# Recommendation head on one core: one tile at a time in straight code instead of pairs of tiles in loops

## The chip, the cores and the metric

The kernel runs on one core of a Trainium2 chip. The metric is device time in microseconds (us) of one execution. Three runs of the kernel before took 92.36, 91.6 and 91.91 us, median 91.91. The profile belongs to an execution of its own, which took 91.44 us; its span from the first to the last instruction is 89.5 us, so 1.94 us lie around the span.

## The reference

For each of 2048 pairs (user, item) the reference looks up a user row and an item row of 32 numbers each, runs the 64 numbers through two dense layers of 128 with bias and relu, and feeds a head with 1250 outputs. The head's input is the one-hot vector of the item beside the 128 hidden numbers:

```python
users, items = interactions[:, 0], interactions[:, 1]
all_embed = concatenate([users_emb_w[users], items_emb_w[items]], axis=1)   # 2048 x 64
h = relu(all_embed @ w1.T + b1)                                             # 2048 x 128
h = relu(h @ w2.T + b2)                                                     # 2048 x 128
cross = one_hot(items, 1250)
return sigmoid(concatenate([cross, h], axis=1) @ w_head.T + b_head)         # 2048 x 1250
```

All of it is fp32. The product with the one-hot vector is a row of the head's weights, so the kernels gather that row along with the item's embedding.

## The kernel before, in words

The 2048 pairs are cut into 16 tiles of 128 pairs, one pair per partition. A tile's slot in `rows` holds 64 embedding numbers and then 1250 logits, which the gather fills with the one-hot part of the product. Two tiles make a group (J = 2), eight groups in all.

- **POOL** issues two indirect gathers per tile: 5128 bytes per pair from the item table (line 173) and 128 bytes per pair from the user table (line 177). From the fifth tile on it first waits until the tile four places earlier has landed.
- **DVE** splits a group's embeddings into a rounded part and a rest (`split_embeddings`, lines 216 and 218), copies the transposed embeddings out of PSUM (`copy_embT`, 222), makes the rest of the second hidden layer (`split_h2`, 228) and adds a tile's head product to its logits (`add_rows`, 235; the last tile in three pieces, 279). `add_bias` (238) adds the bias to the logits of three tiles.
- **PE** transposes a group (353), runs layer 1 as two products of rounded numbers (358, 359), layer 2 in fp32 (363: one product of 256 columns is two instructions), and per tile the head: passes of three matmuls each (512, 512 and 226 columns) for rounded times rounded, rounded times rest, rest times rounded, and in the loop a fourth that adds the bias (377). The last tile's head is done piece by piece (387).
- **ACT** does relu of layer 1 (298), relu of layer 2 twice, once rounded and once full (302, 303), and the sigmoid of a tile's logits in place (309).
- **SP** loads small weights, then waits for each tile's sigmoid and issues its output of 640 KB (149), the last tile's in three pieces (154).

Each engine runs its own list in order and waits on semaphores. Prologue and end are written out; the groups between run in a `Fori` on PE, DVE, ACT and SP. PE's order in a group g is: head of its first tile, layer 2 of group g+1, transpose of group g+2, head of its second tile, layer 1 of group g+2. Bias parts for PE are made on DVE from a two-row copy of the bias (201, 203), and a full bias tile for `add_bias` by six PE products at the start (405) and a copy on ACT (294).

Of the kernel before, what the change touches and what calls it, by code (L numbers as in the profile page):

```python
# [5 lines left out]
P = 128  # L6
BANK = 512
J = 2
# [9 lines left out]
def rec_head_kernel(nc, pairs, user_rows, item_rows, w1T, b1, w2T, b2, w_hiddenT, b_head, out):  # L18

# [18 lines left out]
    GROUPS = TILES // J  # L38
    GP = J * P
    chunks = [(c, min(BANK, N - c)) for c in range(0, N, BANK)]  # L40
    BANKS = len(chunks)
    assert B % (P * J) == 0 and H1 == P and H2 == P and 2 * K1 == P and item_rows.shape[1] == ITEM_ROW

    assert GROUPS % 2 == 0 and GROUPS >= 6 and IN_FLIGHT == 2 * J

    pairs_v = pairs.rearrange("(p t) c -> p (t c)", p=P)
    out_v = out.rearrange("(p t) n -> p (t n)", p=P)

    with ExitStack() as ctx:
# [9 lines left out]

# [3 lines left out]

        w1T_f = sb("w1T_f", [2 * K1, H1], F32)
        w1T_hi = sb("w1T_hi", [2 * K1, H1], F32R)
        w1T_lo = sb("w1T_lo", [2 * K1, H1], F32R)
# [7 lines left out]
        bias_f = sb("bias_f", [2, N], F32)  # L76
        bias_hi = sb("bias_hi", [2, N], F32R)
        bias_parts = sb("bias_parts", [P, N], F32R)
        bias_sel = sb("bias_sel", [P, P], F32R)

        bias_all = sb("bias_all", [P, N], F32)
        ones = sb("ones", [1, P], F32)
        minus_on_lo = sb("minus_on_lo", [2, 1], F32)
        warm = sb("warm", [P, 1], F32)

        emb = sb("emb", [P, J * 2 * K1], F32)
        embT = sb("embT", [2 * K1, GP], F32R)
        h1T = sb("h1T", [H1, GP], F32)
        h2T_f = sb("h2T_f", [H2, GP], F32)
        h2T_hi = sb("h2T_hi", [H2, GP], F32R)  # L90
        h2T_lo = sb("h2T_lo", [H2, GP], F32R)

        acc = [psum(f"acc{s}", [P, BANKS * BANK], F32) for s in range(J)]
        ps_in = psum("ps_in", [P, BANK], F32)
        ps_l2 = psum("ps_l2", [P, BANK], F32)
# [7 lines left out]
        s_rows = [sem(f"s_rows{i}") for i in range(IN_FLIGHT)]  # L103
# [3 lines left out]
        s_w1_parts = sem("s_w1_parts")  # L107
        s_hid_hi = sem("s_hid_hi")
        s_hid_lo = sem("s_hid_lo")
        s_bias_parts = sem("s_bias_parts")  # L110
        s_bias_spread = sem("s_bias_spread")
        s_bias_all = sem("s_bias_all")
        s_biased = sem("s_biased")
        s_emb_hi = sem("s_emb_hi")
        s_emb = sem("s_emb")
# [4 lines left out]
        s_l2 = sem("s_l2")  # L120
        s_h2 = sem("s_h2")
        s_h2_lo = sem("s_h2_lo")
        s_acc_free = sem("s_acc_free")
        s_acc = sem("s_acc")
        s_prob = sem("s_prob")
# [5 lines left out]
        def logits(t):  # L131
            return rows[:, bass.ds(t * ROW + K1, N)]

        def last_logits(c, n):
            at = (TILES - 1) * ROW + K1 + c
            return rows[:, at:at + n]
# [3 lines left out]
        @block.sync  # L140
        def _(sp):
            sp.dma_start(idx[:], pairs_v).then_inc(s_idx, 16)
            sp.dma_start(bias_f[:], b_head.rearrange("(a n) -> a n", a=1).to_broadcast((2, N))).then_inc(s_bhead, 16)
            sp.dma_start(w1T_f[0:K1, :], w1T).then_inc(s_w1, 16)
            sp.dma_start(w2T_sb[:], w2T).then_inc(s_w2, 16)
            with sp.Fori(0, TILES - 1) as t:

                sp.wait_ge(s_prob, t + 1)
                sp.dma_start(out_v[:, bass.ds(t * N, N)], logits(t)).then_inc(s_out, 16)

            for i, (c, n) in enumerate(chunks):
                sp.wait_ge(s_last_prob, i + 1)
                at = (TILES - 1) * N + c
                sp.dma_start(out_v[:, at:at + n], last_logits(c, n)).then_inc(s_out, 16)

            sp.wait_ge(s_out, 16 * (TILES - 1 + BANKS))

        @block.gpsimd
        def _(pool):
# [4 lines left out]

            pool.wait_ge(s_idx, 16)

            for t in range(TILES):
                landed = s_rows[t % IN_FLIGHT]

                if t >= IN_FLIGHT:  # L170
                    pool.wait_ge(landed, 32 * (t // IN_FLIGHT))
# [4 lines left out]
                ).then_inc(landed, 16)  # L176
# [3 lines left out]
                ).then_inc(landed, 16)  # L180

        @block.vector
        def _(dve):
            nc.vector.memset(ones[:], 1.0).then_inc(s_const, 1)
            nc.vector.memset(warm[:], 0.0).then_inc(s_const, 1)
            nc.vector.memset(minus_on_lo[:], -1.0).then_inc(s_const, 1)
            nc.vector.memset(bias_sel[:].bitcast(F32), 0.0).then_inc(s_const, 1)

            nc.vector.memset(bias_parts[:].bitcast(F32), 0.0).then_inc(s_acc_free, 1)
            dve.wait_ge(s_const, 4)  # L190
            nc.vector.memset(minus_on_lo[0:1, :], 0.0).then_inc(s_const, 1)
            nc.vector.memset(bias_sel[0:2, :].bitcast(F32), 1.0).then_inc(s_const, 1)
            dve.wait_ge(s_w1, 32)
            nc.vector.tensor_copy(w1T_hi[:], w1T_f[:]).then_inc(s_w1_parts, 1)
            dve.wait_ge(s_w1_parts, 1)
            nc.vector.tensor_tensor(w1T_lo[:], w1T_f[:], w1T_hi[:].bitcast(F32), ALU.subtract).then_inc(s_w1_parts, 1)

            dve.wait_ge(s_bhead, 16)
            dve.wait_ge(s_const, 6)
            dve.wait_ge(s_acc_free, 1)  # L200
            nc.vector.tensor_copy(bias_hi[:], bias_f[:]).then_inc(s_bias_parts, 1)
            dve.wait_ge(s_bias_parts, 1)
            nc.vector.scalar_tensor_tensor(
                out=bias_parts[0:2, :], in0=bias_hi[:].bitcast(F32), scalar=minus_on_lo[:], in1=bias_f[:],
                op0=ALU.mult, op1=ALU.add).then_inc(s_bias_parts, 1)
# [4 lines left out]
            def split_embeddings(g, first, nth):  # L210

                for j in range(J):
                    dve.wait_ge(s_rows[first + j], nth * 32)
                tiles = rows[:, bass.ds(g * J * ROW, J * ROW)].rearrange("p (j r) -> p j r", j=J)[:, :, 0:K1]
                parts = emb[:].rearrange("p (j s k) -> p j s k", j=J, s=2)
                nc.vector.tensor_copy(parts[:, :, 0, :].bitcast(F32R), tiles).then_inc(s_emb_hi, 1)  # L216
                dve.wait_ge(s_emb_hi, g + 1)
                nc.vector.tensor_tensor(parts[:, :, 1, :], tiles, parts[:, :, 0, :], ALU.subtract).then_inc(s_emb, 1)  # L218

            def copy_embT(g):  # L220
                dve.wait_ge(s_xT, g + 1)
                nc.vector.tensor_copy(embT[:], ps_in[:, 0:GP]).then_inc(s_embT, 1)  # L222

            def split_h2(g, j):

                dve.wait_ge(s_h2, g * J + j + 1)
                at = slice(j * P, (j + 1) * P)
                nc.vector.tensor_tensor(h2T_lo[:, at], h2T_f[:, at], h2T_hi[:, at].bitcast(F32),  # L228
                                        ALU.subtract).then_inc(s_h2_lo, 1)

            def add_rows(g, j):
                t = g * J + j

                dve.wait_ge(s_acc, t + 1)
                nc.vector.tensor_tensor(logits(t), acc[j][:, 0:N], logits(t), ALU.add).then_inc(s_acc_free, 1)  # L235

            def add_bias(t):
                nc.vector.tensor_tensor(logits(t), logits(t), bias_all[:], ALU.add).then_inc(s_biased, 1)  # L238

            def step(g, first, nth):  # L240
                split_embeddings(g + 2, first, nth)
                add_rows(g, 0)
                split_h2(g + 1, 0)
                copy_embT(g + 2)
                add_rows(g, 1)
                split_h2(g + 1, 1)

            split_embeddings(0, 0, 1)
            copy_embT(0)
            dve.wait_ge(s_bias_all, 1)  # L250
            add_bias(0)
            split_embeddings(1, J, 1)
            split_h2(0, 0)
            split_h2(0, 1)
            copy_embT(1)
            add_bias(1)
            dve.wait_ge(s_biased, 1)
            add_rows(0, 0)
            split_embeddings(2, 0, 2)

            split_h2(1, 0)
            copy_embT(2)
            dve.wait_ge(s_biased, 2)
            add_rows(0, 1)
            split_h2(1, 1)
            with dve.Fori(0, (GROUPS - 4) // 2) as i:
                step(2 * i + 1, J, i + 2)
                step(2 * i + 2, 0, i + 3)
            step(GROUPS - 3, J, TILES // IN_FLIGHT)
            add_rows(GROUPS - 2, 0)  # L270
            split_h2(GROUPS - 1, 0)
            add_bias(TILES - 1)
            add_rows(GROUPS - 2, 1)
            split_h2(GROUPS - 1, 1)
            add_rows(GROUPS - 1, 0)
            dve.wait_ge(s_biased, J + 1)
            for i, (c, n) in enumerate(chunks):
                dve.wait_ge(s_last_acc, i + 1)
                nc.vector.tensor_tensor(last_logits(c, n), acc[J - 1][:, c:c + n], last_logits(c, n),
                                        ALU.add).then_inc(s_last_sum, 1)  # L280

        @block.scalar
        def _(act):
            act.dma_start(w_hid_f[:], w_hiddenT).then_inc(s_hidden, 16)
            act.dma_start(w1T_f[K1:2 * K1, :], w1T).then_inc(s_w1, 16)
# [3 lines left out]
            act.wait_ge(s_const, 2)  # L289
# [3 lines left out]
            act.wait_ge(s_bias_spread, 1)  # L293
            nc.scalar.activation(bias_all[:], acc[1][:, 0:N], ACT.Copy).then_inc(s_bias_all, 1)

            def relu_1(g):
                act.wait_ge(s_l1, g + 1)
                nc.scalar.activation(h1T[:], ps_in[:, 0:GP], ACT.Relu, bias=b1_sb[:]).then_inc(s_h1, 1)  # L298
# [161 lines left out]
```

## Time and profile before

| What | Value |
|---|---|
| runs | 92.36, 91.6, 91.91 us; median 91.91 |
| profiled execution | 91.44 us, span 89.5 us |
| PE busy | 56.2 us, 63% of the span, 237 matmuls |
| PE weight load busy | 43.1 us, 48% |
| DVE, ACT, POOL busy | 43.0, 36.8 and 35.0 us |
| chain that ended last | PE 41%, another core or an unknown queue 23%, DMA 8%, DVE 7%, issue 6%, ACT 6% |
| HBM | 11.56 MB read, 10.24 MB written |
| DMA queues | gathers (q0) 10.77 MB, outputs and small loads of SP (q1) 10.37 MB, loads of ACT (q10) 0.67 MB |

Engines are PE (matmul), PEld (its weight load), DVE, ACT, POOL and SP; a q behind a name means that engine's instruction queue, or, with a number, a DMA queue. The chain is followed back from the last instruction: each piece is the work, or the wait, that held up the next one. A wait that the profile can't put down to a recorded event stands as "another core or an unknown queue" in the chain and as "remote" in other views. Ends of matmuls are modelled.

### The profile page before, as it was taken

Reading aid. Unit: us, or ns where it says so; the run is one execution under the profiler, and the core shown is the slowest. Engines: PE = TensorE matmul, PEld = TensorE weight load, DVE = VectorE, ACT = ScalarE, POOL = GpSimd, SP = SyncE. Lnnn points to the kernel's source line nnn. Section 1 sums busy time; section 2 is a strip of 40 time slices with the busy share of each in tenths; the row PEclk is TensorE's granted clock in tenths of the full one; section 3 lists DMA queues with packets and bytes.
Section 4 is the critical chain, followed back from the end, with each engine's and each line's share of the span. In section 5 each row is a group of like instructions: output and inputs, shape, how many; then the busy total and the mean of one; then the engine's idle time right before and its main releaser. Section 6 shows DMA issues by size and latency. Waiting matters only on the chain.

```text
span 89.5 us, 934 instructions
## 1 busy us (share of the span) xinstructions
PE 56.2 (63%) x237; PEld 43.1 (48%) x237; DVE 43.0 (48%) x73; ACT 36.8 (41%) x62; POOL 35.0 (39%) x38
## 2 busy tenths in 40 slices
PE   0059414549977729039900079999999999999000
PEld 0033112248856427038600048888888888887000
DVE  5149428056719045010000196575885856998500
ACT  0650501310285404300000268477677877756900
POOL 3378887788777787777871000000000000000000
PEclk9999999999999999955598556999999999999965
DMA  0879539778678999989998104716645567564793
GB/s 16 301 166 259 208 51 287 271 215 241 177 279 171 397 362 414 389 317 418 372 360 315 39 0 189 315 71 286 264 163 230 201 286 286 208 243 161 310 381 133
DMA packets 6294, 21.83 MB, mean 244 GB/s; under 512 B 1298, under 2 KB 1938, under 8 KB 6292
## 3 DMA queue, kind: packets, MB, share of 16 engines
q0 software_dynamic: 2816, 10.77, 37.3%
q1 hardware_dynamic: 2964, 10.37, 28.9%
q10 hardware_dynamic: 512, 0.67, 2.2%
q8 instruction: 1, 0.02, 0.1%
q14 instruction: 1, 0.01, 0.0%
HBM read 11.56 MB, written 10.24 MB: 243 GB/s over the span
## 4 chain that ended last, share of the span: by engine, by line
PE 41%; another core or an unknown queue 23%; DMA 8%; DVE 7%; issue 6%; ACT 6%; POOL 3%; ACTq 1%; DVEq 0%
PE acc L377 32%; DMA rows<-user_rows,idx 5%; PE ps_l L363 4%; DVE rows L235 3%; PE ps_in L353 3%; DMA idx<-pairs 3%; ACT rows L309 3%; POOL rows L173 2%; DVE rows L238 2%; ACT h2T_f L303 1%; POOL rows L177 1%; ACT rows L346 1%; DVE embT L222 1%; PE ps_in L358 1%
## 5 line engine op out<-in xcount | busy, mean ns | idle before, releaser
L235 DVE TENSOR_TENSOR rows<-acc,rows 128x1250 f32 (+1 forms) x15 | 21.9, 1458 | 20.4 <-remote 11.6
L309 ACT ACTIVATE rows<-rows (+1 forms) x15 | 18.7, 1250 | 8.7 <-DVE rows L235 8.7
L177 POOL DMA_INDIRECT rows<-user_rows,idx x16 | 19.0, 1186 | 4.9 <-issue 4.9
L173 POOL DMA_INDIRECT rows<-item_rows,idx x16 | 15.3, 958 | 6.7 <-issue 4.6
L302 ACT ACTIVATE h2T_hi<-ps_l,b_sb 128x128 fp32r<-128x128 f32 x16 | 5.9, 366 | 22.4 <-remote 19.2
L377 PE MATMUL acc<-w_hid_hi,h2T_hi 128*128 128x512 f32 (+1 forms) x45 | 14.0, 427 | 0.0
L377 PE MATMUL acc<-w_hid_lo,h2T_hi 128*128 128x512 f32 (+1 forms) x45 | 12.4, 388 | 0.0
L377 PE MATMUL acc<-w_hid_hi,h2T_lo 128*128 128x512 f32 (+1 forms) x45 | 12.1, 381 | 0.0
L363 PE MATMUL ps_l<-h1T,w2T_sb 128*128 128x256 f32 x16 | 6.0, 464 | 8.1 <-ACT h1T L298 7.3
L377 PE MATMUL acc<-bias_parts,bias_sel 128*128 128x512 f32 (+1 forms) x39 | 10.2, 371 | 0.0
L377 PEld LDWEIGHTS acc<-w_hid_hi,h2T_hi 128*128 128x128 f32 x45 | 8.9, 226 | 1.0
L377 PEld LDWEIGHTS acc<-w_hid_lo,h2T_hi 128*128 128x128 f32 x45 | 8.6, 220 | 1.7
L377 PEld LDWEIGHTS acc<-w_hid_hi,h2T_lo 128*128 128x128 f32 x45 | 8.1, 208 | 1.5
L353 PE MATMUL ps_in<-ident,emb 128*128 128x128 f32 x16 | 4.0, 340 | 7.5 <-DVE emb L218 7.4
L405 PE MATMUL acc<-bias_f,ones 1*128 1x512 f32 (+1 forms) x6 | 4.5, 919 | 5.5 <-issue 5.5
L298 ACT ACTIVATE h1T<-ps_in,b_sb 128x256 f32<-128x256 f32 x8 | 3.8, 474 | 9.9 <-PE ps_in L359 9.9
L377 PEld LDWEIGHTS acc<-bias_parts,bias_sel 128*128 128x128 f32 x39 | 6.7, 200 | 1.3
L353 PEld LDWEIGHTS ps_in<-ident,emb 128*128 128x128 f32 x16 | 2.2, 164 | 10.3 <-DVE emb L218 6.2
L363 PEld LDWEIGHTS ps_l<-h1T,w2T_sb 128*128 128x128 f32 x16 | 2.8, 220 | 9.1 <-ACT h1T L298 7.8
L358 PE MATMUL ps_in<-embT,w1T_hi 128*128 128x256 f32 x8 | 3.1, 389 | 5.5 <-issue 4.9
L216 DVE CAST emb<-rows 128x128 fp32r<-128x128 f32 (+1 forms) x8 | 1.8, 226 | 8.7 <-DMA rows<-user_rows,idx 8.7
L228 DVE TENSOR_TENSOR h2T_lo<-h2T_f,h2T_hi 128x128 fp32r<-128x128 f32 x16 | 4.5, 283 | 3.0 <-ACT h2T_f L303 3.0
(38 smaller groups left out, 43.0 us busy)
## 6 DMA issues: line engine op xcount, KB each, us to landing
probs<-rows SPq DMA_DIRECT2D x15, 625.0 KB
w_hid_f<-w_hiddenT ACTq DMA_DIRECT2D x1, 625.0 KB, 4.4
probs<-rows SPq DMA_DIRECT2D x2, 256.0 KB
rows<-item_rows,idx POOLq DMA_INDIRECT x16
rows<-user_rows,idx POOLq DMA_INDIRECT x16
probs<-rows SPq DMA_DIRECT2D x1, 113.0 KB
w2T_sb<-w2T SPq DMA_DIRECT2D x1, 64.0 KB
w1T_f<-w1T ACTq DMA_DIRECT2D x1, 32.0 KB
```

The lines of the kernel that those rows point to most:

```text
L173: nc.gpsimd.indirect_dma_start(out=rows[:, at + UD:at + ROW], out_offset=None, in_=item_rows, in_offset=bass.IndirectOffsetOnAxis(ap=idx[: ...
L177: nc.gpsimd.indirect_dma_start(out=rows[:, at:at + UD], out_offset=None, in_=user_rows, in_offset=bass.IndirectOffsetOnAxis(ap=idx[:, 2 * ...
L228: nc.vector.tensor_tensor(h2T_lo[:, at], h2T_f[:, at], h2T_hi[:, at].bitcast(F32), ALU.subtract).then_inc(s_h2_lo, 1)
L235: nc.vector.tensor_tensor(logits(t), acc[j][:, 0:N], logits(t), ALU.add).then_inc(s_acc_free, 1)
L298: nc.scalar.activation(h1T[:], ps_in[:, 0:GP], ACT.Relu, bias=b1_sb[:]).then_inc(s_h1, 1)
L302: nc.scalar.activation(h2T_hi[:, at], ps_l2[:, at], ACT.Relu, bias=b2_sb[:])
L309: nc.scalar.activation(logits(t), logits(t), ACT.Sigmoid).then_inc(s_prob, 1)
L353: last = nc.tensor.transpose(ps_in[:, j * P:(j + 1) * P], emb[:, j * P:(j + 1) * P], ident[:])
L358: nc.tensor.matmul(ps_in[:, 0:GP], w1T_hi[:], embT[:], start=True, stop=False)
L363: nc.tensor.matmul(ps_l2[:, 0:GP], w2T_sb[:], h1T[:], start=True, stop=True).then_inc(s_l2, 1)
L377: last = nc.tensor.matmul(acc[j][:, c:c + n], h, w[:, c:c + n], start=(k == 0), stop=(k == len(terms) - 1))
L405: last = nc.tensor.matmul(acc[1][:, c:c + n], ones[:], bias_f[0:1, c:c + n], start=True, stop=True)
```

## The change

Groups and loops are gone; every engine's list is written out for 16 tiles, with constants in its waits. The parts:

- **Transposes.** PE transposes a tile's 64 embedding columns straight from `rows`, in fp32; the split of the embeddings on DVE and the buffer `emb` are gone. Each tile has its own landing semaphore.
- **Layers.** Layer 1 is one fp32 product of 128 columns with `w1T_sb`; layer 2 is fp32 as before but of 128 columns. They stand between the passes of a head: layer 2 of tile t+1 after the bias pass of tile t, the transpose of t+2 after its second pass, layer 1 of t+2 behind its last.
- **Bias.** The bias is loaded as 125 x 10, split on DVE into two 125 x 10 parts, and two DMAs of SP lay these out as two rows of `bias_parts`. PE adds it in every tile, as the first pass. `add_bias`, `bias_all` and the six products at the start are gone.
- **Buffers.** The two parts of the second hidden layer have two slots each; `rows`, the accumulators and the four gathers in flight stay.

```diff
-            with sp.Fori(0, TILES - 1) as t:
-
+            sp.wait_ge(s_const, 3)
+            sp.wait_ge(s_bias_split, 2)
+            for r, part in enumerate((bias_hi, bias_lo)):
+                sp.dma_start(bias_parts[r:r + 1, :].bitcast(F32).rearrange("a (p c) -> a p c", p=BP),
+                             part[:].bitcast(F32)).then_inc(s_bias_row, 16)
+            for t in range(LAST):
                 sp.wait_ge(s_prob, t + 1)
...
+            copy_embT(0)
             copy_embT(1)
...
+            split_h2(0)
+            for t in range(TILES):
+                if t >= 1:
+                    add_rows(t - 1)
+                if t + 1 < TILES:
+                    split_h2(t + 1)
+                if t + 2 < TILES:
+                    copy_embT(t + 2)
...
+            for t in range(TILES):
+                if t + 1 < TILES:
+                    relu_1(t + 1)
+                    relu_2(t + 1)
+                if t >= 1:
+                    sigmoid(t - 1)
...
+            def transpose(t):
+                pe.wait_ge(s_rows[t], 32)
+                nc.tensor.transpose(ps_x[0:K1, 0:P], embedding(t), ident[:]).then_inc(s_xT, 1)
+
+            def layer_1(t):
+                pe.wait_ge(s_embT, t + 1)
+                if t >= 1:
+
+                    pe.wait_ge(s_h2, t)
+                nc.tensor.matmul(ps_h[:, 0:P], w1T_sb[:], embT[:], start=True, stop=True).then_inc(s_l1, 1)
...
+            def head(t):
+                s = t % SLOTS
+                if t >= SLOTS:
+                    pe.wait_ge(s_sum, t - SLOTS + 1)
+                one_pass(t, bias_sel[:], bias_parts, True, False)
+                if t + 1 < TILES:
+                    layer_2(t + 1)
+                pe.wait_ge(s_h2_hi, t + 1)
+                one_pass(t, h2T_hi[s][:], w_hid_hi, False, False)
+                if t + 2 < TILES:
+                    transpose(t + 2)
+                one_pass(t, h2T_hi[s][:], w_hid_lo, False, False)
                 pe.wait_ge(s_h2_lo, t + 1)
...
+                one_pass(t, h2T_lo[s][:], w_hid_hi, False, True).then_inc(s_acc, 1)
+                if t + 2 < TILES:
+                    layer_1(t + 2)
```

`one_pass` is the three matmuls of one pass. The last tile's head is done piece by piece as before, with the bias as a fourth term. Before the first head PE runs transpose, layer 1 and layer 2 of tile 0, then transpose and layer 1 of tile 1, and waits for the bias rows and the parts of the head's weights.

## Rows read from the trace of the kernel before

**Rows 1.** Chain of waits, the whole span: start us, us, what.
```profile
36.62 14.36 another core or an unknown queue
...
59.47 0.44 PE ps_l L363 x2
59.91 0.22 PE ps_in L353 x2
60.13 2.29 PE acc L377 x12
...
81.01 1.47 DVE rows L235
```

**Rows 2.** Timeline, 25 to 54 us: start us, us, engine, line, operation, idle before.
```profile
25.50 0.60 PE L363 MATMUL ps_l<-h1T,w2T_sb 128*128 128x256 f32 x2
...
26.14 0.37 ACT L302 ACTIVATE h2T_hi<-ps_l,b_sb 128x128 fp32r<-128x128 f32 x1 [0.38 <-PE ps_l L363]
...
30.15 0.60 PE L363 MATMUL ps_l<-h1T,w2T_sb 128*128 128x256 f32 x2
...
33.07 0.44 PE L353 MATMUL ps_in<-ident,emb 128*128 128x128 f32 x2 [2.32 <-DVE emb L218]
...
34.86 0.37 ACT L302 ACTIVATE h2T_hi<-ps_l,b_sb 128x128 fp32r<-128x128 f32 x1 [4.79 <-remote]
...
35.06 0.73 PE L377 MATMUL acc<-bias_parts,bias_sel 128*128 128x512 f32 x3
...
39.05 0.42 DVE L222 CAST embT<-ps_in 128x256 fp32r<-128x256 f32 x1 [3.23 <-remote]
...
51.12 1.46 DVE L235 TENSOR_TENSOR rows<-acc,rows 128x1250 f32 x1 [11.65 <-remote]
...
53.64 1.39 PE L377 MATMUL acc<-w_hid_hi,h2T_hi 128*128 128x512 f32 x3
```

**Rows 3.** Stretches of 5 us: busy time per engine, PE clock, DMA share, GB/s.
```profile
25.00:30.00 5.00, 3.84 (x21) 3.11 (x21) 2.19 (x4) 3.56 (x7) 3.78 (x4) 1.00 0.90 264
...
35.00:40.00 5.00, 1.26 (x7) 0.92 (x5) 0.72 (x2) 1.62 (x3) 3.77 (x4) 0.81 1.01 363
...
45.00:50.00 5.00, 0.00 (x0) 0.00 (x0) 0.00 (x0) 0.00 (x0) 1.88 (x2) 0.84 0.82 296
50.00:55.00 5.00, 2.92 (x8) 2.01 (x9) 3.85 (x7) 3.00 (x7) 0.00 (x0) 0.50 0.02 8
```

**Rows 4.** DMA queues, 45 to 48 us and 75 to 80 us: packets, MB, share.
```profile
q0 software_dynamic: 266, 0.99, 95.3%
...
q8 instruction: 1, 0.02, 1.2%
```

**Rows 5.** Timeline of the first half: gather issues and what stands beside them.
```profile
5.21 1.25 ACT L292 ACTIVATE w_hid_hi<-w_hid_f 128x1250 fp32r<-128x1250 f32 x1 [0.85 <-DMA w_hid_f<-w_hiddenT]
...
7.51 3.31 POOL L177 DMA_INDIRECT rows<-user_rows,idx  x1 [0.30 <-issue]
...
8.55 1.44 DVE L207 TENSOR_TENSOR w_hid_lo<-w_hid_f,w_hid_hi 128x1250 fp32r<-128x1250 f32 x1
...
12.38 0.25 DVE L216 CAST emb<-rows 128x128 fp32r<-128x128 f32 x1 [2.38 <-DMA rows<-user_rows,idx]
...
14.87 1.54 POOL L177 DMA_INDIRECT rows<-user_rows,idx  x1 [0.30 <-issue]
...
20.52 1.87 POOL L177 DMA_INDIRECT rows<-user_rows,idx  x1 [0.31 <-issue]
...
25.98 4.65 SPq L149 DMA_DIRECT2D probs<-rows  x2
...
46.40 0.94 POOL L177 DMA_INDIRECT rows<-user_rows,idx  x1 [0.30 <-issue]
```

**Rows 6.** Groups by line and shape: count, busy us, mean ns, idle before.
```profile
L309 ACT ACTIVATE rows<-rows x10 | 12.5, 1249 | 5.3 <-DVE rows L235 5.3
...
L238 DVE TENSOR_TENSOR rows<-rows,bias_all 128x1250 f32<-128x1250 f32 x3 | 4.4, 1452 | 0.0
```

More of the change, by code:

```diff
@@ L7 @@
 BANK = 512
-J = 2
+SLOTS = 2
 IN_FLIGHT = 4
@@ L102, in rec_head_kernel @@
         s_bhead = sem("s_bhead")
-        s_rows = [sem(f"s_rows{i}") for i in range(IN_FLIGHT)]
+        s_rows = [sem(f"s_rows{t}") for t in range(TILES)]
         s_zero = sem("s_zero")
@@ L208, in _ @@
                                     ALU.subtract).then_inc(s_hid_lo, 1)
[L210 to L218, printed above, removed]
@@ L237, in add_bias @@
[L237 to L248, printed above, removed]
-            copy_embT(0)
-            dve.wait_ge(s_bias_all, 1)
@@ L269, in _ @@
[L269 to L276, printed above, removed]
+                nc.vector.tensor_tensor(logits(t), acc[t % SLOTS][:, 0:N], logits(t), ALU.add).then_inc(s_sum, 1)
+            copy_embT(0)
+            copy_embT(1)
+            split_h2(0)
@@ new lines, in relu_2, with sigmoid @@
+            def relu_2(t):
+                act.wait_ge(s_l2, t + 1)
+                nc.scalar.activation(h2T_hi[t % SLOTS][:], ps_h[:, P:2 * P], ACT.Relu,
+                                     bias=b2_sb[:]).then_inc(s_h2_hi, 1)
+                if t >= 1:
+                    act.wait_ge(s_h2_lo, t)
+                nc.scalar.activation(h2T_f[:], ps_h[:, P:2 * P], ACT.Relu, bias=b2_sb[:]).then_inc(s_h2, 1)
+            def sigmoid(t):
+                act.wait_ge(s_sum, t + 1)
+                nc.scalar.activation(logits(t), logits(t), ACT.Sigmoid).then_inc(s_prob, 1)
@@ L404, in _ @@
-            for c, n in chunks:
-                last = nc.tensor.matmul(acc[1][:, c:c + n], ones[:], bias_f[0:1, c:c + n], start=True, stop=True)
-            last.then_inc(s_bias_spread, 1)
             pe.wait_ge(s_ident, 1)
             transpose(0)
-            pe.wait_ge(s_w1_parts, 2)
+            pe.wait_ge(s_w1, 16)
             layer_1(0)
@@ L414, in _ @@
             transpose(1)
+            layer_1(1)
+            pe.wait_ge(s_const, 4)
+            pe.wait_ge(s_bias_row, 32)
             pe.wait_ge(s_hid_lo, 1)
-            pe.wait_ge(s_bias_parts, 2)
-            head(0, 0, False)
-            layer_1(1)
-            head(0, 1, False)
-            layer_2(1)
-            transpose(2)
-            layer_1(2)
-            with pe.Fori(1, GROUPS - 2) as g:
-                step(g, True, True)
-            step(GROUPS - 2, True, False)
-            head(GROUPS - 1, 0, True)
-            last_head()
+            for t in range(LAST):
+                head(t)
+            last_head(LAST)
 def kernel(r_interactions, L0_rec_users_emb_w, L0_rec_items_emb_w, L0_rec_w1, L0_rec_b1, L0_rec_w2, L0_rec_b2,
```

235 lines of the change are left out of this document (68 added, 167 removed).

## The prediction, made before the changed kernel was built or run

> **What bounds the kernel now.** I read the chain of waits first. After 59 us it is PE without a gap: a group of two tiles takes layer 2 (0.44 us), two transposes (0.22), two heads (2.29 each) and layer 1 [rows 1]. From the head that starts at 53.64 us to the chain's first DVE add at 81.01, just behind the head of the last tile but one, lie 27.4 us for ten tiles, 2.74 each [rows 1, 2]; a tail of 8.5 us to the span's end follows. The chain's other large piece is 14.36 us that it can't name [rows 1].
>
> The timeline says what that piece is. Early, PE's results are seen at once: layer 2 of 25.50 to 26.10 is taken up by ACT at 26.14. Then they come late. Layer 2, ended at 30.75, is taken up at 34.86 (4.1 us late); the transpose, ended at 33.51, at 39.05 (5.5); the head, ended at 35.79, at 51.12 (15.3) [rows 2]. The waiting engines had nothing else to do, and PE's own instructions went on until it lacked input. So results of PE are reported late, not computed late. The stretches show the company: DMA share 0.90 at 25 to 30 us, 1.01 at 35 to 40, 0.82 at 45 to 50, 0.02 after 50 [rows 3]; at 45 to 48 the gathers alone fill 95.3% [rows 4]. The release at 51.0 falls on the end of the gathers, 3.7 us after POOL's last issue ended at 47.34 [rows 5]. I read it so: while outputs and gathers together fill the DMA engines, PE's completions trickle; when the gathers are through, they flow. Between 39.05 and 51.0 some 24 PE instructions (one head) got through, 0.5 us each; between 34.86 and 39.05 four, 1.05 each. By 51.0 five heads (tiles 0 to 4) had been run. The time is therefore: end of the gathers, G = 51.0; restart 2.6 (to 53.64); ten tiles, 27.4; tail 8.5; around the span 1.94. Sum 91.4, the profiled execution's own time; the median of the runs is 0.5 higher.
>
> **The change, part by part.**
>
> *Gathers earlier.* POOL's issue normally takes 0.94 us; three took 3.31, 1.54 and 1.87, beside DVE passes over 1250 columns, among them two of `add_bias` (1.45 each) [rows 5, 6]. That is 3.9 us in excess. After the change one such pass is left, the rest of the head's weights, starting when ACT's 1.25 us copy ends at 6.46; it should hold one issue until about 8.7, 1.5 us. Net 2.4: POOL ends at 44.9, G = 48.6. Bounds: 48 if that hold shrinks too; 51.0 if the DMA engines, not the issues, set G.
>
> *First tiles earlier.* Gone ahead of the first head are the six bias products, the bias copy, the splits of layer 1's weights and of the embeddings, and the wait for groups of two. Tile 1 landed before at 12.3, 1.5 after its issue ended at 10.82 [rows 5]; now at about 11.4. Transpose 0.35, copy 0.3, layer 1 at the low clock 0.6: first head at 12.7. At half clock a head is twice 2.29, with transposes and layers 5.7, so tile 0 is summed by PE at about 18; add 1.46, sigmoid 1.25 [rows 2, 6]: first output issued near 20.8 instead of 25.98 [rows 5]. This saves nothing by itself, since G covers it; it moves the crowding forward.
>
> *How many heads are run by G.* The first late result ended 4.8 us after the first output's issue, so lateness starts near 25.6. By then tiles 0, 1 and 2 are through (18.6, then about 2.9 each), as three were before at 30.3. Until G remain 23.0 us against 20.2. A tile now has 34 PE instructions instead of 30: 24 in the head, 2 transpose, 4 and 4 for the fp32 layers (an fp32 product is two matmuls with two loads). At 0.5 us each that is 17 us per tile, and PE runs ahead of its reports by what it has input for: two more heads, five in all. At 1.05 us each only one more, four. I take five: the 0.5 is from the longer sample, and before also ran two.
>
> *A tile's price on PE.* Layer 2 per tile 0.22 and transpose 0.11 are unchanged (half of 0.44 and of 0.22). Layer 1 becomes a fp32 product like layer 2's: 0.22 instead of the 0.12 that 2.74 less head, layer 2 and transpose leaves. The bias pass was already in the loop. So +0.10: 2.84, ten tiles 28.4. Cover: per tile DVE has one pass of 1.46 and two short ones of at most 0.42, 2.3 in all, and ACT three of 0.37 and a sigmoid of 1.25, 2.4, both under 2.84 [rows 2, 6]. What is tight is ACT's order: relu of layer 1 stands behind the sigmoid, and PE wants its result one bias pass (0.57) later; relu 0.4 fits by 0.17. If it doesn't fit, up to 0.3 per tile, 3 us in all; I take nothing.
>
> *Waits moved.* PE now stands in the middle of a head for the landing of tile t+2, and its later passes queue behind that. Before G the landings lead; after G all have landed: nothing. Relu of layer 2 waits for `split_h2` of the tile before, done one tile earlier: nothing. SP waits for the bias split and issues two DMAs ahead of all outputs; they have from about 5.5 to 12.7 us, and the first output follows at 20.8, so they cost nothing; late by some us, they would still be within G. The end (last head with 12 matmuls instead of 9, 0.6 us) lies beside the add and sigmoid of tile 14 and the outputs in flight: nothing, at most 0.6.
>
> *Loops gone.* Instruction fetches show in the DMA queues: one packet of q8 at 75 to 80 us, 1.2% of 16 engines for 5 us, so about 1 us, with PE busy there. Straight PE code needs perhaps two more, 0 to 3 us; I take nothing. A rule speaks against that reading of the loops: the Trainium skill, Runtime: NRT & Kernel Launch, section Instruction fetch mechanics, says that a taken branch out of the fetched window stalls until the target page has come, and that kernels therefore prefer unrolling. By it the nameless waits could be fetches that vanish with the loops, and the sum would be that of the second rival below; by the rows it stays as here.
>
> *Sum.* 48.6 + 2.6 + 28.4 + 8.5 + 1.9 = 90.0, against 91.4 for the profiled execution; on the scale of the median 90.5.
>
> **The rivals.**
>
> *Crowding from the gathers' pace, slower.* POOL's held issues gave the DMA engines pauses before 22.4 us; after it the issues come at their full pace, and the first late result follows 8 us later [rows 2, 5]. If pace alone brings the lateness, it now starts near 17, not 25.6, with one head run, and G comes with three or four. It decides at the fifth head: each head missing at G costs 2.84. Four give 93.3, three 96.2 on the median's scale. For it: lateness lasted at 45 to 48 us with gathers alone. Against: at 26.14 results were on time at a share of 0.90.
>
> *No lateness at all, much faster.* If the nameless waits belong to the loops (fetches, or waits on register values, the first late result falls into the first pass of the loops), straight code runs through: first head 12.7, tile 0 to 18.6, fourteen heads at 2.84 to 58.4, tail 8.5, around 1.9: 68.8, up to 74 if transfers of 21.83 MB crowd it. For it: lateness begins with the loops. Against: it ends with the gathers and not with the loops, which run on to 73 us with results on time; and the queues show no fetch near 51 us.
>
> *Lateness milder.* Outputs come 5 us earlier and leave room between them; eight heads are run by G: 48.6 + 2.6 + 19.9 + 8.5 + 1.9 + 0.5 = 82.0; with seven 84.8, with nine 79.
>
> *The change doesn't do what it says:* straight PE code fetched late (3 us) and ACT's order not fitting (3 us) give 93 to 96 with five heads.
>
> **How the numbers follow.** About 1% (0.9 us) is what can be told from no change. Five heads (87.5 with six, to 92.9 with G at 51.0): 0.40, of which 0.26 under 91.0, 0.10 within 1%, 0.04 above. Pace rival: 0.26, of which 0.06 within 1% (where four heads meet an early G), 0.20 above. Milder: 0.15, all faster. No lateness: 0.14, all faster. Not as it says: 0.05, of which 0.01 within, 0.04 slower. Faster 0.55, same 0.17, slower 0.28. Time 90.5. The range from 79 to 96 leaves out the no-lateness case and the far end of the pace rival, about 0.19. Signs are split, so the likeliest case has its own range: 87.5 to 93.
>
> **What would show it.** In the changed profile: POOL's last issue ends near 45, and the DMA share falls off near 48.6; the first output is issued near 21; between 25 and 48 DVE and ACT wait for "remote" while PE stands; five heads are over by then; afterwards a tile takes 2.84 us of PE with no gaps. Wrong it would be if PE ran on through 25 to 48 us with results on time (second rival), if waits for remote came before the first output moved (first rival), or if PE had gaps behind relu of layer 1 after 50 us.

## The result, and the profile after

The changed kernel takes 102.52 us (median of ten runs, 101.04 to 104.12), the kernel before on the same chips 92.36 (ten runs, 91.26 to 95.73). With the runs in the chip's slower state left out, the ratio is 1.1075, 95% interval 1.0997 to 1.1154. The change makes the kernel 11% slower, where 90.5 us and faster were forecast. The profiled execution took 103.28 us, its span is 101.1, so 2.2 us lie around it.

First the chain of waits of the changed kernel (start us, us, what); it answers to [rows 1].

```profile
21.33 3.86 another core or an unknown queue
...
26.97 22.78 another core or an unknown queue
...
57.53 0.42 PE ps_h L252 x2
57.95 0.77 PE acc L260 x3
58.72 0.23 PE ps_h L256 x2
58.94 0.57 PE acc L260 x3
59.51 0.11 PE ps_x L245
59.62 1.16 PE acc L260 x6
...
93.09 1.47 DVE rows L184
```

The piece without a name, 14.36 us before, is 22.78 us now, and it begins at 27 us instead of 37. Behind it one tile of PE repeats without a gap: layer 1 (0.42), the bias pass (0.77), layer 2 (0.23), the next pass (0.57), the transpose (0.11) and the last two passes (1.16 for both). From one layer 1 to the next it is 3.23 to 3.25 us.

The timeline of the changed kernel from 21 to 50 us shows whose report is late. Columns are start, length, engine, line and operation; in brackets stands how long the engine had been idle.

```profile
21.38 0.49 PE L256 MATMUL ps_h<-h1T,w2T_sb 128*128 128x128 f32 x2
...
22.28 0.27 PE L245 MATMUL ps_x<-ident,rows 128*64 128x128 f32 x1
...
22.96 0.74 PE L260 MATMUL acc<-w_hid_hi,h2T_lo 128*128 128x512 f32 x3
...
25.21 0.37 ACT L217 ACTIVATE h2T_hi<-ps_h,b_sb 128x128 fp32r<-128x128 f32 x1 [3.88 <-remote]
...
26.99 0.37 SPq L130 DMA_DIRECT2D probs<-rows  x1
...
32.94 0.28 DVE L175 COPY embT<-ps_x 64x128 f32<-64x128 f32 x1 [6.78 <-remote]
33.28 0.79 PE L252 MATMUL ps_h<-embT,w1T_sb 64*128 64x128 f32 x2 [9.57 <-issue]
...
43.89 0.94 POOL L152 DMA_INDIRECT rows<-user_rows,idx  x1 [0.30 <-issue]
46.27 1.46 DVE L184 TENSOR_TENSOR rows<-acc,rows 128x1250 f32<-128x1250 f32 x1 [13.05 <-remote]
49.77 0.37 ACT L213 ACTIVATE h1T<-ps_h,b_sb 128x128 f32<-128x128 f32 x1 [22.80 <-remote]
```

Layer 2 of tile 2 ended at 21.87 and ACT took it up at 25.21, 3.3 us late; the transpose of tile 3 ended at 22.55 and DVE took it up at 32.94, 10.4 late; the head of tile 1 ended at 23.70 and its add began at 46.27, 22.6 late; layer 1 of tile 3 ended at 34.07 and ACT took it up at 49.77, 15.7 late. Reports of the other engines came at once in the same stretch: SP issued 0.02 us after the sigmoid that ended at 26.97, and PE began layer 1 0.06 us after DVE's copy ended at 33.22. The first late report comes before the first output is issued (26.99). What is still late is taken up soon after POOL's last issue (over at 44.83; the gathers' last packets end by 47.4): the add of head 1 at 46.27, relu of layer 1 at 49.77.

Last, stretches of 5 us of the changed kernel: length, busy time (and instructions) of PE, PEld, DVE, ACT, POOL, then PE clock, DMA share and GB/s.

```profile
20.00:25.00 5.00, 3.71 (x19) 2.58 (x17) 1.46 (x1) 0.37 (x1) 3.77 (x4) 1.00 0.92 266
25.00:30.00 5.00, 0.00 (x0) 0.00 (x0) 0.29 (x1) 1.76 (x3) 3.78 (x4) 0.68 0.91 315
...
40.00:45.00 5.00, 0.00 (x0) 0.00 (x0) 0.00 (x0) 0.00 (x0) 3.77 (x4) 0.50 0.92 275
...
60.00:65.00 5.00, 5.00 (x27) 3.84 (x26) 3.02 (x5) 3.24 (x6) 0.00 (x0) 1.00 0.37 147
```

Between 40 and 45 us nothing computes at all; POOL alone is at work, with four gathers every 5 us. The idle PE is granted 0.50 (1.2 GHz) there.

### The profile page after: what moved, and what is told of

It is laid out like the page before. It is cut to its first block, busy times and chain, and to the rows that moved or that the text cites. A ratio compares the mean times of both kernels' runs of the same rounds, so it can differ in the third digit from the quotient of the medians.

```text
span 101.1 us, 784 instructions
## 1 busy us (share of the span) xinstructions
PE 58.7 (58%) x272; PEld 45.6 (45%) x272; DVE 34.9 (35%) x57; ACT 37.1 (37%) x69; POOL 31.5 (31%) x38
## 4 chain that ended last, share of the span: by engine, by line
PE 51%; another core or an unknown queue 26%; DMA 8%; ACT 5%; issue 2%; DVE 2%; POOL 1%; ACTq 1%
PE acc L260 37%; PE ps_h L252 7%; PE ps_h L256 5%; DMA rows<-user_rows,idx 4%; DMA idx<-pairs 3%; ACT rows L226 2%; PE ps_x L245 2%; DVE rows L184 1%; POOL rows L148 1%; ACT rows L239 1%; ACT h1T L213 1%; ACT h2T_hi L217 1%; ACT h2T_f L222 1%; ACTq L41 1%
## 5 line engine op out<-in xcount | busy, mean ns | idle before, releaser
L184 DVE TENSOR_TENSOR rows<-acc,rows 128x1250 f32<-128x1250 f32 x15 | 21.9, 1460 | 24.8 <-remote 13.1
L213 ACT ACTIVATE h1T<-ps_h,b_sb 128x128 f32<-128x128 f32 x16 | 5.9, 367 | 40.3 <-remote 22.8
L226 ACT ACTIVATE rows<-rows 128x1250 f32<-128x1250 f32 x15 | 18.7, 1247 | 1.5 <-DVE rows L184 1.5
L148 POOL DMA_INDIRECT rows<-item_rows,idx x16 | 15.7, 984 | 7.7 <-issue 4.6
L256 PE MATMUL ps_h<-h1T,w2T_sb 128*128 128x128 f32 x32 | 7.4, 317 | 15.4 <-ACT h1T L213 14.8
L252 PE MATMUL ps_h<-embT,w1T_sb 64*128 64x128 f32 x32 | 8.6, 354 | 10.6 <-issue 9.6
L260 PE MATMUL acc<-w_hid_hi,h2T_hi 128*128 128x512 f32 (+1 forms) x45 | 13.4, 410 | 0.0
L256 PEld LDWEIGHTS ps_h<-h1T,w2T_sb 128*128 128x128 f32 x32 | 5.4, 214 | 17.1 <-ACT h1T L213 15.5
L252 PEld LDWEIGHTS ps_h<-embT,w1T_sb 64*128 64x128 f32 x32 | 5.3, 208 | 14.9 <-issue 13.9
L217 ACT ACTIVATE h2T_hi<-ps_h,b_sb 128x128 fp32r<-128x128 f32 x16 | 5.9, 367 | 14.7 <-PE ps_h L256 9.4
L245 PE MATMUL ps_x<-ident,rows 128*64 128x128 f32 x16 | 4.9, 307 | 10.6 <-DMA rows<-user_rows,idx 10.6
L175 DVE COPY embT<-ps_x 64x128 f32<-64x128 f32 x16 | 4.4, 278 | 13.1 <-remote 6.8
```

The source lines that it names most:

```text
L148: nc.gpsimd.indirect_dma_start(out=rows[:, at + UD:at + ROW], out_offset=None, in_=item_rows, in_offset=bass.IndirectOffsetOnAxis(ap=idx[: ...
L175: nc.vector.tensor_copy(embT[:], ps_x[0:K1, 0:P]).then_inc(s_embT, 1)
L184: nc.vector.tensor_tensor(logits(t), acc[t % SLOTS][:, 0:N], logits(t), ALU.add).then_inc(s_sum, 1)
L213: nc.scalar.activation(h1T[:], ps_h[:, 0:P], ACT.Relu, bias=b1_sb[:]).then_inc(s_h1, 1)
L217: nc.scalar.activation(h2T_hi[t % SLOTS][:], ps_h[:, P:2 * P], ACT.Relu, bias=b2_sb[:]).then_inc(s_h2_hi, 1)
L226: nc.scalar.activation(logits(t), logits(t), ACT.Sigmoid).then_inc(s_prob, 1)
```

## The experiments

The question: what makes PE's reports late? The forecast's reading was outputs and gathers together; its first rival was the gathers' pace. Each kernel below is the changed kernel with one edit, e8 excepted.

**e1, one tile's gathers in flight.** POOL waits for a tile's landing before it issues the next.

```diff
-IN_FLIGHT = 4
+IN_FLIGHT = 1
```

> The changed kernel, but POOL waits for the landing of tile t-1 before it issues the gathers of tile t (one tile in flight instead of four). Theory A (gathers that follow one another without a pause delay the reports of PE): with a pause of 1 to 2 us after each tile, no consumer of a PE result waits for 'remote'; heads follow the landings at about 4.5 to 5 us per tile, the last tile lands near 5 + 16 x 4.7 = 80 us and the time is 90 to 96 us. Theory B (the delay comes with any gather traffic, or with PE's own instruction rate): remote waits of 3 to 20 us stay, and the time is over 100 us.

114.74 us. No wait of any engine is put down to remote; instead POOL waits. From the list of waits (total us, times, longest):

```profile
POOL rows L148 <- DMA rows<-user_rows,idx: 56.7, 15, 5.3
```

With pauses the reports are on time. The time is worse for another reason: POOL can begin a tile only every 4.9 to 7.5 us, 6.0 on average, sixteen times one after another. The 90 to 96 us expected had counted on 4.5 to 5 and were missed.

**e2 and e3, plain loads instead of indirect gathers.** The same bytes go to the same slots, by POOL (e2) or by SP (e3); the rows are not those of the pairs.

```diff
-                nc.gpsimd.indirect_dma_start(
-                    out=rows[:, at + UD:at + ROW], out_offset=None, in_=item_rows,
...
-                nc.gpsimd.indirect_dma_start(
-                    out=rows[:, at:at + UD], out_offset=None, in_=user_rows,
...
+                nc.gpsimd.dma_start(rows[:, at + UD:at + ROW], item_rows[(t % 9) * P:(t % 9) * P + P, :]).then_inc(s_rows[t], 16)
+                nc.gpsimd.dma_start(rows[:, at:at + UD], user_rows[t * P:(t + 1) * P, :]).then_inc(s_rows[t], 16)
```

> The changed kernel with the indirect gathers replaced by plain loads of the same bytes issued by POOL at the same places (128 consecutive item rows and user rows; so the rows looked up are not those of the pairs). Theory A1 (what delays PE's reports is DMA issued by POOL, with descriptors that it writes itself): remote waits of over 5 us stay between 20 and the end of the loads, time over 95 us. Theory A2 (the indirect form alone): PE's results are on time, and the time falls to 65 to 80 us.

> The changed kernel with the gathers replaced by plain loads of the same bytes issued by SP, four tiles in flight, all ahead of the outputs (rows not those of the pairs). Theory A1 (POOL-issued DMA delays PE's reports): no remote waits although the DMA engines are as full; the loads are through near 40 us, the time is set by PE or the outputs, 65 to 80 us. Theory C (any load traffic that fills the DMA engines does it): remote waits of over 5 us until the loads are through.

78.67 and 77.07 us. Stretches of e2, columns as above:

```profile
25.00:30.00 5.00, 5.00 (x28) 3.88 (x26) 2.72 (x6) 3.55 (x7) 3.11 (x7) 1.00 1.03 386
30.00:35.00 5.00, 5.00 (x28) 4.15 (x28) 3.11 (x4) 3.15 (x8) 0.32 (x1) 1.00 1.01 413
```

The DMA engines are fuller than in any 5 us of the changed kernel (at most 0.97 and 331 GB/s), outputs and loads together, and PE doesn't stop from 20 to 70 us. In e2 and e3 no engine waits for remote. (In e2 PE stands once, from 13.5 to 19.0 us, ahead of its first head; no result of PE is late there, and the profile doesn't name what ended that wait.) POOL issues these loads faster than the gathers, two every 1.4 to 2.1 us between 12 and 23 us. So neither full DMA engines nor the outputs by themselves delay a report; it is something of the indirect form.

**e4, layer 1 on 128 rows.** The upper halves of `w1T_sb` and `embT` are filled with zeros once, and layer 1 multiplies 128 rows.

```diff
-        w1T_sb = sb("w1T_sb", [K1, H1], F32)
+        w1T_sb = sb("w1T_sb", [P, H1], F32)
...
-        embT = sb("embT", [K1, P], F32)
+        embT = sb("embT", [P, P], F32)
...
+            nc.vector.memset(w1T_sb[K1:P, :], 0.0).then_inc(s_const, 1)
+            nc.vector.memset(embT[K1:P, :], 0.0).then_inc(s_const, 1)
```

> The changed kernel with layer 1 on 128 rows instead of 64: the lower half of embT and of w1T are zeros set once, so the result is the same. After the gathers a tile takes 3.23 us on PE where 2.84 was worked out; the excess stands as 0.2 us before layer 1 and 0.2 us before the bias pass. Theory D (weights for another number of rows are not loaded beside the running matmul): with 128 rows throughout both gaps go, a tile takes 2.84 to 2.9 us, and the time falls by 13 x 0.39 = 5 us. Theory E (the gaps come from the waits that stand there): a tile keeps 3.2 us and the time stays within 1%.

99.72 us (97.94 to 100.12, four runs), ratio to the kernel before 1.0695 (1.0543 to 1.0846). Late reports stay (ACT waits 20.7 us for remote in one piece). The timeline of the changed kernel around layer 1:

```profile
60.03 0.75 PE L260 MATMUL acc<-w_hid_hi,h2T_lo 128*128 128x512 f32 x3
60.71 0.29 PEld L252 LDWEIGHTS ps_h<-embT,w1T_sb 64*128 64x128 f32 x2 [0.24 <-issue]
60.71 0.49 PE L252 MATMUL ps_h<-embT,w1T_sb 64*128 64x128 f32 x2
```

and the same place, and the relu behind it, in e4:

```profile
58.00 0.30 PEld L258 LDWEIGHTS ps_h<-h1T,w2T_sb 128*128 128x128 f32 x2 [0.20 <-ACT h1T L215]
...
59.58 0.73 PE L262 MATMUL acc<-w_hid_hi,h2T_lo 128*128 128x512 f32 x3
...
60.05 0.30 PEld L254 LDWEIGHTS ps_h<-embT,w1T_sb 128*128 128x128 f32 x2
60.15 0.39 PE L254 MATMUL ps_h<-embT,w1T_sb 128*128 128x128 f32 x2
```

With 64 rows the weight load starts only when the pass before it is nearly over (60.71, the pass ends at 60.78); with 128 rows it starts inside it (60.05, the pass ends at 60.31). In the chain of e4 layer 1 takes 0.23 instead of 0.42 us and the bias pass 0.57 instead of 0.77, but layer 2 0.37 instead of 0.23, since PE now waits for relu of layer 1: a tile takes 2.99 us, 0.24 less. Both gaps are gone, as theory D had it, but of the 5 us expected 2.8 came.

The Trainium skill, TensorE: Matmul & The Clock Gate, section Step-by-step: what each phase is for, has weight loads pulled ahead of running matmuls when row groups don't conflict or the load goes to the background buffer, and says that the number of rows doesn't enter the time of a load. On the second the trace agrees (two loads take 0.29 us with 64 rows, 0.30 with 128). On the first it agrees for 128 rows behind 128; a load of 64 rows behind 128, or of 128 behind 64, was not pulled ahead, at 0.2 us each way.

**e5, a pause on POOL.** A memset of 512 unused columns before each tile's gathers from the second on, 0.54 us and 0.17 to the next instruction.

```diff
+        spacer = sb("spacer", [P, 7680], F32)
...
+                if t >= 1:
+                    nc.gpsimd.memset(spacer[:, (t - 1) * 512:t * 512], 0.0)
```

> The changed kernel with a POOL memset of 512 unused columns per partition ahead of each tile's gathers, so that POOL pauses some 0.5 to 0.9 us per tile; four tiles stay in flight. Theory A (indirect gathers that follow one another without a pause delay PE's reports): remote waits fall from 46 us in all to under 5, the gathers last until about 55 us, PE sets the time at 3.23 us a tile from about 15 us on: 15 + 16 x 3.23 + 10 = 75 to 82 us. Theory F (only an empty gather queue, as with one tile in flight, lets the reports through): remote waits of over 20 us stay and the time is 100 us or more.

75.95 us. POOL needs 2.9 us for a tile instead of 2.5. Stretches of e5:

```profile
25.00:30.00 5.00, 5.00 (x28) 3.91 (x26) 2.46 (x6) 3.87 (x7) 4.06 (x6) 1.00 0.96 329
40.00:45.00 5.00, 5.00 (x29) 4.08 (x28) 3.17 (x4) 3.08 (x8) 4.22 (x6) 1.00 1.01 414
```

PE never stops from 15 to 65 us, with the same work, the same gathers and more DMA traffic at a time than in the changed kernel. In this one run 0.4 us more per tile on POOL take 27 us off; e12 runs the same kernel again.

**e6, two tiles' gathers in flight,** and **e7, no user lookup** (the user's 32 numbers are set to a constant; one indirect gather per tile).

```diff
-IN_FLIGHT = 4
+IN_FLIGHT = 2
```

```diff
-                nc.gpsimd.indirect_dma_start(
-                    out=rows[:, at:at + UD], out_offset=None, in_=user_rows,
...
```

> The changed kernel with two tiles in flight instead of four. A tile lands about 4.5 us after its issue begins and POOL issues one per 2.5 us, so the wait hardly holds POOL back while nothing else loads the queues, and holds it as soon as landings are slower. Theory A: about as late as the changed kernel, 95 to 104 us. Theory G (it is the number of gathers outstanding that matters, not the lack of pauses): remote waits under 5 us, 75 to 82 us.

> The changed kernel without the user gathers (the 32 user columns are set once; this leaves the user lookup out): half as many indirect DMAs, 97.5% of the bytes, POOL free to issue a tile every 1.25 us until the wait for four tiles in flight holds it, which gives it pauses. Theory A: POOL then waits for landings each tile, so it pauses, and remote waits are under 5 us although the queues stay full; 70 to 80 us. Theory G (gathers outstanding, or full queues of gathers): remote waits until the gathers end near 40 us, 85 to 95 us.

85.2 and 74.72 us. Stretches of e6:

```profile
20.00:25.00 5.00, 3.32 (x18) 2.58 (x19) 1.62 (x3) 2.13 (x4) 3.67 (x5) 1.00 0.93 273
25.00:30.00 5.00, 1.46 (x6) 0.93 (x6) 1.46 (x1) 0.37 (x1) 2.80 (x4) 0.53 1.01 351
30.00:35.00 5.00, 5.00 (x16) 3.71 (x15) 0.81 (x3) 1.96 (x4) 3.52 (x4) 0.50 0.78 262
```

e6 holds both cases: from 10.7 us on POOL goes at 2.5 to 2.6 us per tile until it waits longer for landings at 26 us, and reports come late (a head that ended at 22.79 is taken up at 27.66). From then on it goes at 3.1 to 3.7, the lateness shrinks to 0.4 us at 34.8, and behind that no report is late. Its time lies between those expected (95 to 104, or 75 to 82). In e7 POOL issues one gather every 1.58 us from 13 to 24 us (two in 3.2), later one in 1.9 to 3.1, and no report is late.

**e8, the pause of e5 in the kernel before,** by the same edit.

> The kernel before with the same POOL memset of 512 unused columns per partition ahead of each tile's gathers. Theory A: its nameless waits of 5.8 and 14.4 us go; PE sets the time at 2.74 us a tile from 19 us on, or the landings at about 3.2 us a tile: 19 + 16 x 2.74 + 10 = 73 to 80 us. Theory F: 88 to 95 us.

82.62 us, where 73 to 80 were expected. Waits for remote fall from 34 us in all (19.2 on ACT, 14.9 on DVE) to 5.4 (2.3 and 3.1), none over 1.6. The same cure works in the kernel with loops, so it has the same illness. What bounds it now is the pace itself, up to the landing of the fourteenth of the sixteen tiles at 55.4, and then 2.74 us per tile on PE.

**e9, a small pause** (e5 with 32 columns instead of 512, 0.14 us, which fits into the idle 0.30 us ahead of an issue), and **e10, half the bytes** (the item gather fetches 657 of 1282 numbers; the rest of the one-hot part is left out).

```diff
-                    out=rows[:, at + UD:at + ROW], out_offset=None, in_=item_rows,
+                    out=rows[:, at + UD:at + UD + 657], out_offset=None, in_=item_rows,
```

> The changed kernel with a POOL memset of only 32 unused columns per partition ahead of each tile's gathers, which should lengthen POOL's time for a tile from 2.5 to about 2.6 or 2.7 us. Theory A (it is the rate of the gathers, and there is a point between 2.5 and 2.9 us per tile): remote waits of 10 us or more stay, 85 to 100 us. Theory H (any other POOL instruction between the gathers lets the reports through): remote waits under 3 us, 75 to 78 us.

> The changed kernel with item rows of half the length (657 of 1282 numbers; the rest of the logits is set to zero once by a long DVE pass at the start, which delays the first head to about 20 us; this leaves out half of the one-hot part): as many gathers at the same 2.5 us per tile, half the bytes. Theory A1 (the density of indirect DMAs on POOL delays the reports, whatever they carry): remote waits of over 10 us between 20 and 47 us, over 92 us. Theory G (gather transfers that leave the queues no pause): with half the bytes the queues have pauses, no remote waits, 76 to 84 us.

103.13 (above the 85 to 100 expected) and 101.6 us, both with POOL at 2.5 us per tile. Waits of e9:

```profile
ACT h1T L216 <- remote: 22.1, 1, 22.1
...
DVE rows L187 <- remote: 14.4, 1, 14.4
```

and stretches of e10:

```profile
30.00:35.00 5.00, 0.00 (x0) 0.00 (x0) 1.46 (x1) 0.14 (x1) 3.78 (x5) 0.50 0.65 214
40.00:45.00 5.00, 0.00 (x0) 0.00 (x0) 0.29 (x1) 1.00 (x3) 3.78 (x5) 0.79 0.53 141
```

with two lines of its timeline:

```profile
36.92 0.41 PE L246 MATMUL ps_x<-ident,rows 128*64 128x128 f32 x1
...
49.62 0.28 DVE L176 COPY embT<-ps_x 64x128 f32<-64x128 f32 x1 [4.66 <-remote]
```

An added POOL instruction does nothing as long as the pace stays. And at a DMA share of 0.53 to 0.76, with half the bytes, PE still stands for 18 of the 25 us from 25 to 50 (23 in the changed kernel). So full DMA engines are not needed; how closely indirect DMAs follow one another is enough. The latest report of e10, of the transpose that ended at 37.33, comes 12.3 us late, against 22.6 in the changed kernel. Whether the bytes have a share in that isn't shown, since e10 also begins its first head 3.5 us later.

**e11, 128 rows and the 512-column pause together,** the edits of e4 and e5.

> The changed kernel with both: layer 1 on 128 rows and the POOL memset of 512 columns ahead of each tile's gathers. If the two effects are separate, the time is 75.95 less 16 x 0.35 = 70 to 71 us, or 71 to 73 if the landings at 2.9 us per tile set the pace. If a tile's 3.2 us was a limit of another engine behind PE, it stays at 75 to 76 us.

78.95 us (76.62 to 79.68, four runs), above all that was expected: no gain on e5. A tile takes 3.0 us on PE, but in the profiled run (79.5 us) reports come 0.5 to 2.3 us late again from 31 to 51 us. So 2.9 us per tile stood near an edge; the next two runs tried that.

**e12, e5 again in four runs,** and **e13, e11 with 768 columns of pause** (0.75 us, POOL 3.12 us per tile).

```diff
-                    nc.gpsimd.memset(spacer[:, (t - 1) * 512:t * 512], 0.0)
+                    nc.gpsimd.memset(spacer[:, (t - 1) * 768:t * 768], 0.0)
```

> The changed kernel with the 512-column POOL memset before each tile's gathers (as e5), now timed in rounds. If on-time reports at 2.9 us per two gathers are a property of the pace: 75 to 78 us in every run, some 17% below the kernel before. If e5 was one lucky execution near a margin (e11 at the same pace had mild lateness): a spread of several us, 76 to 90.

> Layer 1 on 128 rows as in e4, and a 768-column POOL memset before each tile's gathers: POOL needs about 3.2 us per tile instead of 2.9. Theory A (the lateness hangs on how fast POOL issues indirect gathers, and e11 stood at its edge): no piece of an unknown queue and no late layer 1, 3.0 us per tile on PE behind landings every 3.2 us, 72 to 75 us. Rival B (the lateness that came back in e11 goes with the quicker PE or with the outputs beside it, not with POOL's pace): late pieces at 32 to 51 us again, 77 us or more.

81.19 us (81.05 to 81.69), ratio 0.887 (0.8766 to 0.8974), and 76.09 us (75.63 to 76.72), ratio 0.830 (0.818 to 0.842), on one chip. The kernel of e12 is that of e5, on another chip, and 5.2 us slower. Neither expectation came true: it is above 75 to 78 us, and its four runs lie close together. Timeline of e12:

```profile
47.69 0.48 PE L255 MATMUL ps_h<-embT,w1T_sb 64*128 64x128 f32 x2 [0.52 <-DVE embT L178]
...
50.23 0.37 ACT L216 ACTIVATE h1T<-ps_h,b_sb 128x128 f32<-128x128 f32 x1 [2.60 <-remote]
```

and of e13:

```profile
31.97 0.30 PE L250 MATMUL ps_x<-ident,rows 128*64 128x128 f32 x1 [1.72 <-DMA rows<-user_rows,idx]
...
32.31 0.28 DVE L180 COPY embT<-ps_x 64x128 f32<-64x128 f32 x1 [1.65 <-PE ps_x L250]
```

In e12 layer 1 ended at 48.17 and ACT took it up 2.1 us later; the lateness begins near 36 us. In e13 a transpose is taken up 0.04 us after its end; where PE stands, it waits for a landing, named as such. So a longer pause takes the lateness away under the quicker PE too. Nor is it the number of gathers under way: in e5 and e13 the median gather takes 7.5 to 9.1 us from issue to landing, so two to three tiles are under way, and reports are on time; in the changed kernel it takes 4.5 to 4.6, so fewer than two are, and reports are late. But PE now runs up against the gathers: the chain of e13 is POOL's issues and pauses to 52.8 us, the last tile's landing (8.78), the rest of one head and the whole next one. It is 17% faster than the kernel before; 72 to 75 us, which were expected, it did not reach, since 16 tiles at 3.12 us and that landing end at 61.6.

All runs in one table; the pace is the time in which POOL issues two indirect gathers:

| Run | Pace, us | PE's reports | us |
|---|---|---|---|
| changed kernel, e4, e9, e10 | 2.5 | late, by up to 22.6, 24.7, 23.9 and 12.3 us | 102.5, 99.7, 103.1, 101.6 |
| e11, e12 | 2.9 | from 31 (e11) or 36 us (e12) to 51 late by 0.2 to 2.3 | 79.0, 81.2 |
| e6 | 2.5, then 3.1 to 3.7 | late, on time from 35 us on | 85.2 |
| e8 (kernel before) | 2.9 | a few late, waits up to 1.6 | 82.6 |
| e5 | 2.9 | on time | 75.95 |
| e13 | 3.12 | on time | 76.1 |
| e7 | 3.2, later more | on time | 74.7 |
| e1 | 4.9 to 7.5 | on time | 114.7 |
| e2, e3 | no indirect gathers | on time | 78.7, 77.1 |

## Why the prediction was wrong

**What bounds the kernel.** That PE's results are reported late, not computed late, and that they are released about when the gathers end, was right: e5 changes nothing on PE and its standstill is gone. The cause put to it was wrong. "While outputs and gathers together fill the DMA engines" is refuted three ways: the first late report comes ahead of the first output, e2 is fuller and on time, e10 is half empty and late. What is shown is the pace of indirect gathers on POOL. The first rival had the pace, though by way of pauses for the DMA engines, which e10 doesn't bear out; and the sign set down for it came true, a wait for remote (from 21.33) ahead of the first output (26.99).

**Gathers earlier** was right in its number: POOL's last issue ends at 44.83 us (44.9 forecast). In part that was luck. The one held issue cost 0.5 us instead of 1.5, but POOL's first issue, taken as unchanged, began at 4.54 instead of 3.59 us. G plus restart, 51.2 in the sum, comes out at 93.09 − 13 × 3.23 = 51.1, counted back from the chain's first add over thirteen tiles.

**First tiles earlier** was too hopeful: the first output was issued at 26.99 instead of 20.8. The first head began at 15.12 instead of 12.7: the forecast counted one transpose, one copy and one layer 1 from tile 1's landing on, but PE ran transpose (10.62), layer 1 (11.48) and layer 2 (12.85) of tile 0 first. And the sigmoid of tile 0 already stood behind a late report on ACT (25.21).

**How many heads are run by G** is the step that failed. It said: "The first late result ended 4.8 us after the first output's issue, so lateness starts near 25.6", and five heads by G. Lateness began with layer 2 of tile 2, ended at 21.87, and two heads were through by G. Two things in it went wrong, the start of the lateness and its rate.

The start: before, three issues had taken 3.31, 1.54 and 1.87 us beside DVE passes over 1250 columns [rows 5]; these were unplanned pauses, and the first late result ended at 30.75, 8.4 us after the last of them was over. Two of the passes (timeline of the kernel before):

```profile
14.14 1.45 DVE L238 TENSOR_TENSOR rows<-rows,bias_all 128x1250 f32<-128x1250 f32 x1
...
20.12 1.45 DVE L238 TENSOR_TENSOR rows<-rows,bias_all 128x1250 f32<-128x1250 f32 x1
```

and the one that is left in the changed kernel:

```profile
6.36 1.46 DVE L170 TENSOR_TENSOR w_hid_lo<-w_hid_f,w_hid_hi 128x1250 fp32r<-128x1250 f32 x1 [1.06 <-ACT w_hid_hi L209]
...
7.19 1.45 POOL L148 DMA_INDIRECT rows<-item_rows,idx  x1 [0.30 <-issue]
8.94 0.94 POOL L152 DMA_INDIRECT rows<-user_rows,idx  x1 [0.30 <-issue]
```

In all four cases the held issue ends 0.82 or 0.83 us after such a pass, which reads two operands from SBUF; `add_rows`, which reads one from PSUM, holds none (23.02 to 24.48 before, beside issues of 0.94 at 22.70 and 23.94). In the changed kernel one issue is held, early and by 0.5 us, where the forecast had 1.5; from 8.94 on every issue takes 0.94 or 0.95, and lateness starts 8.9 us earlier, 21.87 against 30.75. The step counted the 2.4 us of held issues as a gain. The first rival gave this mechanism, but lateness from 17 us on and three or four heads. That the held issues are what delayed the lateness is argued from these times; that pauses of POOL take it away is shown (e5, e6, e8). The time from the last held issue to the first late result isn't fixed: 8.4 us before, 13.2 in the changed kernel, 9.9 in e10. Another reading, that at full pace lateness sets in once PE has come out of its slow start (a pass of a head falls from 1.4 to 0.8 us at 20.6 us here, near 24 before), isn't ruled out by any run. Why several us of full pace go by first is not shown.

The rate: the sum let one PE instruction through per 0.5 us and named 1.05 as the other value. Counted the same way (matmuls and weight loads) in the changed kernel, 8 instructions lie between the results taken up at 25.21 and 32.94, and 12 between those at 32.94 and 46.27: 1.0 and 1.1 us each. At that rate the third head didn't get past its bias pass before G.

**A tile's price on PE** was mis-sized: 3.23 instead of 2.84 us. Layer 1 on 64 rows takes 0.42 instead of 0.22, and the bias pass behind it 0.77 instead of 0.57, each because a weight load with another number of rows isn't hidden under the pass before it (e4). That ACT's order cost nothing was luck: relu of layer 1 fits behind the bias pass because that pass takes 0.77 us. In e4, where it takes the 0.57 of the forecast, PE waits for the relu, and layer 2 takes 0.37 instead of 0.23.

The sum, put right: three missing heads × 2.84 = 8.5, thirteen tiles × 0.39 = 5.1, tail 8.0 instead of 8.5, around the span 2.2 instead of 1.9: 90.0 + 13.4 = 103.4, against 103.28 for the profiled execution. Since the 51.1 was counted back from the end, this shows where the time went and no more.

**Loops gone** came out at nothing, as taken. The three instruction fetches in the queues stand at 60.8, 73.0 and 83.4 us, none of them in the standstill, and PE is busy for 5.00 of 5 us around each. The second rival, with the rule on taken branches of the Trainium skill, Runtime: NRT & Kernel Launch, section Instruction fetch mechanics, falls with that: straight code has a longer nameless wait than the loops had, and a pause on POOL takes most of it from the loops as well (e8). No run here shows a stall of the kind that the rule tells of.

**Still open:** why only PE's reports suffer (those of DVE and ACT that were read came within 0.06 us in the same stretches), what on the way they share with POOL's indirect issues, and where exactly the edge lies: near 2.9 us per pair of gathers, with a difference between chips or between runs that these experiments don't part.

## What to carry to other kernels

When consumers of one engine wait for "remote" while its own instructions have long ended, ask who issues what at that time, and slow that issuer down before touching the engine; here 0.4 us of pause per tile are worth 21 to 27 us in the changed kernel (e12, e5) and 10 in the kernel before (e8). An instruction that holds up another queue may be doing a service, as is argued here: before counting its removal as a gain, ask what the freed queue does at full speed. And a weight load with a different number of rows than its neighbours is paid in full, both going in and coming out, so pad with zeros when the operand is small (here 0.24 us per tile).

## What the runs showed of the hardware

Indirect DMAs that POOL issues at two every 2.5 us delay PE's completion reports, by up to 22.6 us in the changed kernel (DMA share 0.89 to 0.97 from 10 to 45 us) and by up to 12.3 with half the bytes (0.53 to 0.76 from 25 to 45 us). At 2.9 us they came 0 to 2.3 us late in the changed kernel and its variants; in the runs that held 3.1 us or more (e1, e7, e13) none was late. A POOL issue beside a DVE pass over 1250 columns with both inputs in SBUF ended 0.82 or 0.83 us after that pass, in four cases. Plain loads of the same size at 386 to 413 GB/s do not delay PE's reports. A load of 64 rows of weights beside loads of 128 costs 0.2 us on each side.
